# Two-step graph attention: part of step 1's q and k built ahead of the last mask of step 0, the first guess of tile 1 moved up, and the count and the exponentials of step 1 exchanged

**Profiler page.** The page is one execution under the profiler, slowest core; times in us unless marked ns, Lnnn a source line. Parts: engine busy times, 40 slices in busy tenths (PEclk is TensorE's granted clock), DMA queues, the critical chain, the costliest instruction groups (busy, mean ns, idle before and its releaser), DMA issues.

```text
span 1935.0 us, 25962 instructions
## 1 busy us (share of the span) xinstructions
PE 1606.3 (83%) x8028; PEld 1194.9 (62%) x8028; DVE 1687.0 (87%) x3998; ACT 1376.8 (71%) x1555; POOL 1212.0 (63%) x2426
## 2 busy tenths in 40 slices
PE   6789999899999899986839939776997799799973
PEld 3467777676767677775326727554765576576763
DVE  6799999899999999982638989999988988999888
ACT  4488888688888788881458728665886687687851
POOL 0466666466666466650268838765887688788861
PEclk9889999899999999997869969987998899899986
DMA  6255555454555455534022202221222222122212
GB/s 230 88 175 175 183 183 183 133 177 171 177 172 181 141 181 183 184 138 147 1 87 91 93 0 93 94 87 40 93 77 76 90 91 94 58 95 77 89 71 77
DMA packets 67240, 231.08 MB, mean 119 GB/s; under 512 B 6672, under 2 KB 28368, under 8 KB 62160
## 3 DMA queue, kind: packets, MB, share of 16 engines
q1 hardware_dynamic: 61824, 161.50, 25.6%
q10 hardware_dynamic: 5200, 67.29, 9.3%
HBM read 216.45 MB, written 12.32 MB: 118 GB/s over the span
## 4 chain that ended last, share of the span: by engine, by line
PE 28%; POOL 26%; DVE 25%; issue 11%; ACT 8%; ACTq 1%; DMA 1%; DVEq 1%; POOLq 0%
PE ps_adj L482 9%; PE ps_turn L458 6%; PE ps_att L469 5%; DVE small L1097 4%; PE ps_logits L434 4%; POOL g L873 4%; DVE bufs L1053 3%; DVE below L1091 3%; ACT probs_t L668 2%; DVE bufs L1254 2%; POOL g L916 2%; PE ps_logits L423 2%; ACT unused L646 1%; DVE window L1112 1%; DVE small L1111 1%
## 5 line engine op out<-in xcount | busy, mean ns | idle before, releaser
L458 PE MATMUL ps_turn<-eye_sb,bufs 128*128 128x128 f32 x2048 | 325.4, 306 | 263.2 <-DVE bufs L1254 196.0
L668 ACT ACTIVATE probs_t<-ps_turn 128x512 f32<-128x512 f32 x512 | 286.6, 597 | 302.5 <-PE ps_turn L458 291.5
L458 PEld LDWEIGHTS ps_turn<-eye_sb,bufs 128*128 128x128 f32 x2048 | 242.4, 153 | 348.5 <-DVE bufs L1254 206.9
L469 PE MATMUL ps_att<-probs_t,xa 128*128 128x256 f32 x1920 | 429.9, 382 | 1.4 <-ACT probs_t L668 1.4
L469 PEld LDWEIGHTS ps_att<-probs_t,xa 128*128 128x128 f32 x1920 | 360.0, 190 | 90.9 <-issue 42.4
L1091 DVE SCALAR_TENSOR_TENSOR below<-bufs,top_of 128x4096 f32<-128x4096 f32 x65 | 291.4, 4484 | 68.8 <-POOLq L920 59.9
L1097 DVE MAX8 small<-below 128x8 f32<-128x256 f32 x1040 | 345.7, 411 | 0.0
L1053 DVE TENSOR_SCALAR_CACHE_REDUCE bufs<-ps_logits 128x1024 f32<-128x1024 f32 x256 | 301.6, 1212 | 14.2 <-PE ps_logits L434 13.2
L1254 DVE SCALAR_TENSOR_TENSOR bufs<-bufs,tests 128x4096 f32<-128x4096 f32 x64 | 286.6, 4478 | 19.1 <-remote 14.0
L434 PE MATMUL ps_logits<-k_sb,q_sb 64*128 64x512 f32 x1024 | 264.1, 633 | 3.3 <-DVE bufs L1053 2.8
L634 ACT ACTIVATE bufs<-bufs,neg_max 128x2048 f32<-128x2048 f32 x128 | 254.6, 1993 | 4.8 <-DVE neg_max L1059 4.8
(11 more groups left out here) (239 smaller groups left out, 2080.4 us busy)
## 6 DMA issues: line engine op xcount, KB each, us to landing
adj_buf<-adj_t SPq DMA_DIRECT2D x256, 512.0 KB, 4.4
xf<-adj ACTq DMA_DIRECT2D x32, 2048.0 KB, 7.6
z_sum<-z_pair SPq DMA_DIRECT2D x30, 128.0 KB, 1.8
xa<-x SPq DMA_DIRECT2D x8, 256.0 KB, 5.4
probs_t<-x SPq DMA_DIRECT2D x1, 2048.0 KB, 11.4
x_shifted<-probs_t SPq DMA_DIRECT2D x1, 2048.0 KB, 6.9
xa_next<-fin SPq DMA_DIRECT2D x16, 128.0 KB, 2.0
xf_next<-fin SPq DMA_DIRECT2D x16, 128.0 KB, 2.1
```

The costliest lines, as they stand in the source:

```text
L458: mm = pe.transpose(ps_turn[:, f % 2, j * P:(j + 1) * P], bufs[:, buf, blk * P:(blk + 1) * P], eye_sb[:])
L469: mm = pe.matmul(ps_att[:, 0:2 * P], xa[:, j, :], probs_t[:, j, :], start=(j == 0), stop=(j == NT - 1))
L668: act.activation(probs_t[:, 4 * f:4 * f + 4, par * P:(par + 1) * P], ps_turn[:, f % 2, :].rearrange("p (j i) -> p j i", i=P), ACT.Copy).th ...
```

**Old kernel.**

| Quantity | Before |
|---|---|
| median time of 3 runs | 1935.23 us |
| profiled execution, its own time | 1936.8 us |
| its span | 1935.0 us |
| granted TensorE clock, mean | 0.927 of full speed |
| VectorE busy | 1687.0 us (87% of the span) |
| TensorE matmul busy | 1606.3 us (83%) |
| ScalarE busy | 1376.8 us (71%) |
| GpSimd busy | 1212.0 us (63%) |

**Task.**

```
h = relu(layernorm(x));  R = adj + I, each row divided by its sum
Z = 0;  Xf = h;  Xa = h
for n in range(2):
    q = Xa @ W1.T @ W2.T;  k = Xa @ W3.T           # 64 columns each
    probs = softmax(q @ k.T)                       # 4096 x 4096
    keep, in every row, the largest probs until their sum reaches 0.9
    A = kept probs / their sum
    Xf = R @ Xf;  Xa = A @ Xa
    Z = Z + Xf @ U1[n].T + Xa @ U2[n].T
out = x + layernorm(h + Z) * ln_g + ln_b
```

**Patch.** In step 0, after the attention products of tile 30 and in front of the turn of tile 31, TensorE and ScalarE now build groups 0 to 4 of step 1's q and k. Their rows come from a second copy of the new Xa, loaded into buffer 0, and the turned rows go to buffer 1, both free by then. Groups 5 to 7 are built after the last finish of step 0, without waiting for the reload of `xa`; the last two tiles are read from `fin`. In step 1 q and k now come from one product with the joined weights `wqk`, in place of one with `wq2` and one with `wk2`; the second copy of q is made by ScalarE (groups 0 to 4) or VectorE (groups 5 to 7). The part of `first_guess` that needs only the maximum becomes `shape_of`. At the start of both steps GpSimd makes the first guess of tile 1 in front of the second guess of tile 0. In the main loop of step 1 ScalarE makes `count_again` of the next tile in front of the exponentials of the tile after it, and GpSimd makes `last_guess` in front of `first_guess`.

```diff
...
             return fill_of_turn(step, min(2 * p + 2, NT - 1)) + NB
-        guess_order = ([(0, t, m) for t in range(NT) for m in range(GUESSES[0])] +
-                       [(1, 0, 0), (1, 0, 1), (1, 0, 2), (1, 1, 0), (1, 1, 1)] +
-                       [(1, t + late, m) for t in range(NT) for late, m in ((2, 0), (1, 2), (2, 1)) if t + late < NT])
+        guess_order = ([(0, 0, 0), (0, 1, 0), (0, 0, 1)] +
+                       [(0, t + late, m) for t in range(NT) for late, m in ((1, 1), (2, 0)) if t + late < NT] +
+                       [(1, 0, 0), (1, 1, 0), (1, 0, 1), (1, 0, 2), (1, 1, 1)] +
+                       [(1, t + late, m) for t in range(NT) for late, m in ((1, 2), (2, 0), (2, 1)) if t + late < NT])
         guess_count = {one: i + 1 for i, one in enumerate(guess_order)}
         def passes(step, t):
...
                         load_adj(step, p + 1, range(AB, AC))
                     if p + 2 < PAIRS:
                         load_adj(step, p + 2, range(AB))
+                    if step == 0 and p == PAIRS - 1:
+                        sp.wait_ge(turn_full, fill_of_turn(0, NT - BUFS) + NB)
+                        sp.wait_ge(stored, stored_before(0, PAIRS - 2))
+                        sp.dma_start(xa_again[:, 0:(MOST - 2) * D],
+                                     xa_dram[:, 0:MOST - 2, :].rearrange("p t d -> p (t d)")).then_inc(again_most, 16)
                     if p > 0 and (step == 0 or p < PAIRS - 1):
                         store(step, p - 1)
                     if step == 1:
...
                     load_adj(1, 0, range(AB))
                     sp.wait_ge(stored, stored_before(0, PAIRS - 1))
+                    sp.dma_start(xa_again[:, (MOST - 2) * D:MOST * D],
+                                 xa_dram[:, MOST - 2:MOST, :].rearrange("p t d -> p (t d)")).then_inc(again_pair, 16)
                     sp.wait_ge(rows_summed, NT)
                     sp.dma_start(xf[:, 0:MOST, :], xf_dram[:, 0:MOST, :]).then_inc(xf_most_loaded, 16)
                     sp.wait_ge(att_done, PAIRS)
...
         @block.tensor
         def _(pe):
-            pe.wait_ge(loaded_w, 16 * 5)
+            pe.wait_ge(loaded_w, 16 * 6)
             pe.wait_ge(consts, 6)
             for half in range(2):
                 mm = pe.matmul(ps_att[:, half * DA:(half + 1) * DA], w1_sb, w2t_sb, start=True, stop=True)
             mm.then_inc(wq_ready, 1)
-            def build_qk(step):
-
-                for g in range(NB):
+            def rows_of(step, tile):
+
+                if step == 0:
+                    return xa[:, tile, :], xa_top[:, bass.ts(tile, D)]
+                if tile < MOST:
+                    return xa_again[:, bass.ts(tile, D)], again_top[:, bass.ts(tile, D)]
+                return fin[:, 0, tile - MOST, D:2 * D], fin_top[:, bass.ds((2 * (tile - MOST) + 1) * D, D)]
+
+            def build_qk(step, groups):
+
+                for g in groups:
                     n = NB * step + g
                     if step == 0:
                         pe.wait_ge(normed, g + 1)
                     if step == 0 and g == 0:
-                        pe.wait_ge(w_ready, 1)
+                        pe.wait_ge(w_ready, 2)
                     if step == 1 and g == 0:
-                        pe.wait_ge(xa_most_loaded, 16)
+                        pe.wait_ge(again_most, 16)
+                        pe.wait_ge(turn_free, fill_of_turn(0, NT - 1))
+                        pe.wait_ge(adj_copied, PAIRS)
+                        pe.wait_ge(logits_taken, NC * NT)
+                    if step == 1 and g == BEFORE_LAST:
                         pe.wait_ge(turn_free, FILLS)
                     if step == 1 and g == NB - 1:
-                        pe.wait_ge(xa_last_loaded, 16)
+                        pe.wait_ge(again_pair, 16)
+                        pe.wait_ge(fin_ready, 4 * PAIRS)
                     turn_x(step, g)
                     for j in range(G):
-                        rows = xa_top[:, bass.ts(G * g + j, D)]
-                        mm = pe.matmul(ps_att[:, 0:D], rows, rows, start=(g == 0 and j == 0),
-                                       stop=(g == NB - 1 and j == G - 1))
-                    if g > 0:
+                        top = rows_of(step, G * g + j)[1]
+                        mm = pe.matmul(gram_sum, top, top, start=(g == 0 and j == 0),
+                                       stop=(g == NB - 1 and j == G - 1), skip_group_check=True)
+                    if g > groups[0]:
                         product(n - 1)
-                mm.then_inc(gram_ready, 1)
-                product(NB * step + NB - 1)
+                if groups[-1] == NB - 1:
+                    mm.then_inc(gram_ready, 1)
+                product(NB * step + groups[-1])
             def gram_of_keys(step):
...
                 if n >= 2:
                     pe.wait_ge(q_copied, n - 1)
                     pe.wait_ge(k_copied, n - 1)
+                if n >= NB + 2 and n - 2 < NB + BEFORE_LAST:
+                    pe.wait_ge(q_twice, n - NB - 1)
+                if n >= NB:
+                    pe.matmul(ps_logits[:, n % 2, 0:BANK], wqk[:].rearrange("p a b -> p (a b)"), x_turned(n), start=True,
+                              stop=True).then_inc(qk_ready, 1)
+                    return
                 for w, weight in enumerate((wq2, wk2)):
                     mm = pe.matmul(ps_logits[:, n % 2, w * BANK:(w + 1) * BANK], weight[:].rearrange("p a b -> p (a b)"),
-                                   x_t[n % 2], start=True, stop=True)
+                                   x_turned(n), start=True, stop=True)
                 mm.then_inc(qk_ready, 1)
             def logits_of(step, t, chunks=range(NC)):
...
                     mm.then_inc(turn_full, 1)
             for step in range(STEPS):
-                build_qk(step)
+                build_qk(step, range(NB) if step == 0 else range(BEFORE_LAST, NB))
                 gram_of_keys(step)
                 pe.wait_ge(q_copied, NB * (step + 1))
+                pe.wait_ge(q_twice, NB * step)
                 pe.wait_ge(k_copied, NB * (step + 1))
                 logits_of(step, 0, range(0, 2))
                 moments_of(step)
...
                 pe.wait_ge(att_copied, PAIRS * (step + 1) - 1)
                 for f in range(NB):
                     att_of_fill(step, NT - 2, f)
+                if step == 0:
+                    build_qk(1, range(BEFORE_LAST))
+                    pe.wait_ge(xt_copied, NB + BEFORE_LAST)
                 turn(step, NT - 1, lambda f: att_of_fill(step, NT - 1, f))
                 att_of_fill(step, NT - 1, NB - 2)
                 att_of_fill(step, NT - 1, NB - 1).then_inc(att_done, 1)
...
                     root_x(1)
                     act.wait_ge(wq_ready, 1)
                     act.activation(wq2[:].rearrange("p a b -> p (a b)"), ps_att[:, 0:2 * DA], ACT.Copy).then_inc(w_ready, 1)
+                    act.activation(wqk[:, 0, :], ps_att[:, 0:DA], ACT.Copy).then_inc(w_ready, 1)
                 take_x(start)
                 if step == 0:
                     square_x(3)
                     root_x(2)
                     load_rows(0)
                 for n in range(start, end):
-                    g, i = n - start, n % 2
+                    g, i = n - NB * step, n % 2
                     cols = bass.ts(g, BANK)
                     act.wait_ge(qk_ready, n + 1)
-                    act.activation(q_sb[:, cols], ps_logits[:, i, 0:BANK], ACT.Copy).then_inc(q_copied, 1)
+                    q_rows = slice(0, P if step == 0 else DA)
+                    act.activation(q_sb[q_rows, cols], ps_logits[q_rows, i, 0:BANK], ACT.Copy).then_inc(q_copied, 1)
                     if n + 1 < end:
                         take_x(n + 1)
+                    if step == 1 and g < BEFORE_LAST:
+                        keys, part = keys_of(g)
+                        act.activation(q_sb[DA:2 * DA, cols], ps_logits[0:DA, i, 0:BANK], ACT.Copy).then_inc(q_twice, 1)
+                        act.activation(keys, ps_logits[DA:2 * DA, i, 0:BANK], ACT.Copy, accum_out=part).then_inc(k_copied, 1)
                     if step == 0:
                         keys, part = keys_of(g)
                         act.activation(keys, ps_logits[halves[g % 2], i, BANK:2 * BANK], ACT.Copy, accum_out=part)\
...
                         copy_att(step, p - 1)
                     if step == 0 and t + 1 < NT:
                         evaluate(step, t + 1)
+                    if step == 1 and t + 1 < NT:
+                        count_again(step, t + 1)
                     if t + 2 < NT:
                         exp_of(step, t + 2)
                     if step == 0:
                         sum_rows(t)
-                    if step == 1 and t + 1 < NT:
-                        count_again(step, t + 1)
                     if step == 1 and t + 2 < NT:
                         evaluate(step, t + 2)
                     if t == 0:
...
                     if odd and p > 0:
```

(71 more changed lines are left out.)

**Outcome.** The kernel now needs 5.0% more time.

The kernel became slower: 2031.91 us (4 runs, 2027.64 to 2037.67) against 1934.87 us before, a ratio of 1.050 (95% interval 1.047 to 1.053). The profiled execution took 2031.6 us. VectorE's busy time is as before (1686.5 us against 1687.0), so the 97 us are waits.

What follows compares the result with a forecast made beforehand. VectorE was taken to bound the kernel inside the steps and to starve at the step change. The terms summed as 1935 - 19 - 14 - 2 - 12 = 1888 us, with 1866 to 1910 us holding it 8 times in 10.

Steps and rivals of the forecast that it cites:

- Five of the eight groups of step 1's q and k built early: Step change: five groups fill the hole ahead of tile 31's turn, q done near 917 in place of 935.5, about 19 us saved.
- The last finish of step 0: End of step 0: the five early groups were estimated to hold tile 31's turn back by about 4 us.
- Tile 1's early first guess in step 1: Start of step 1: nearly all of VectorE's 15.59 us wait for tile 1's last guess should go, 14 us saved.
- The same move in step 0: Start of step 0: tile 1's first guess moved up gains perhaps 2 us.
- These early parts: Step change and the starts of both steps: savings of 19, 14 and 2 us, 35 us in all.
- The main loop: Step 1's main loop: last guess some 4 us sooner; 12 of VectorE's 31 us of waits kept as gain, ScalarE's wait growing.
- The way to a slower kernel: Step 1's main loop: ScalarE's first-guess wait grows over 3 us a tile, costing some 60 us, near 1960; slower by over 0.2%: 0.05.

**Why the prediction was wrong.**

The main cause is the new order of step 1's main loop, both swaps together, which costs 122.7 us; the prediction had put it at a gain of 12. GpSimd now makes the first guess for tile t + 2 behind the last guess for tile t + 1, where ScalarE has nothing left to do and waits for it: 94.4 us in all for the guess and 107.3 us for the density, the values that GpSimd works out behind the guess and whose exponentials ScalarE takes between the two passes of its evaluation. With these waits ScalarE's loop becomes longer than VectorE's, and what ScalarE delivers late holds up TensorE's turning of tiles, the logits behind it and VectorE. The new loop order alone, put into the kernel before, took 2054.3 us (a single run) against 1931.6; with everything else of the change kept and the loop put back, the kernel took 1909.3 us.

The two swaps crossed, with all else of the change in place (ScalarE's is the count of the next tile ahead of the exponentials of the tile after it, GpSimd's the last guess ahead of the first):

| us | ScalarE: exponentials, then count | ScalarE: count, then exponentials |
|---|---|---|
| GpSimd: first guess, then last guess | 1909.3 | 1977.9 |
| GpSimd: last guess, then first guess | 2184.8 | 2031.9 |

Point by point:

- Five of the eight groups of step 1's q and k built early, forecast at 19 us: right. The last q copy ended at 915.1 us in place of 935.5, and tile 0's search began 17.4 us sooner (963.43 against 980.82). The last finish of step 0 came 4.4 us later, where 4 were forecast for the groups; but step 0's last search already began 1.7 us later (860.87 against 859.15), so the groups themselves account for some 2.7.
- Tile 1's early first guess in step 1, forecast at 14 us: VectorE's wait for tile 1's last guess fell from 15.59 us to 0.33 in the whole change, but not by this alone. With the loop put back, where the count stands behind the exponentials again, 5.06 us of it remained, so the early guess itself gave 10.5.
- The same move in step 0, forecast at 2 us: wrong in sign. VectorE did not wait ahead of tile 1's search there; it waited 5.04 us ahead of tile 0's, and GpSimd now works on tile 1 before tile 0's second guess. That wait became 7.36 us and tile 0's search began 2.2 us later (84.29 against 82.08). In the kernel with the new loop order alone, which lacks this move, the wait is 4.80 us.
- These early parts together gave 22.3 us of run time, where 35 were forecast. In the profiled executions of that kernel and of the one before, tile 2's search starts 29.5 us sooner (1014.43 against 1043.92), and the loop behind it takes 4.8 us longer (834.6 against 829.8).
- The main loop, forecast at a gain of 12 us: wrong, and this is the step that failed. The prediction read that VectorE waits 31.2 us for last guesses, that an earlier count would remove part of it, and that ScalarE's own wait for the first guess, 53.8 us, would grow by so little that 12 us of the gain stay. VectorE's wait for last guesses did fall, from those 31.2 us to 9.9. What failed is that ScalarE's waits were taken to cost only 19 of those 31 us. They rose from 55.7 us (53.8 for the guess, 1.9 for the density) to 201.7 us (94.4 and 107.3), and VectorE got a new wait of 132.3 us for logits. The loop from tile 2's search to the last went from 829.8 to 944.0 us.
- The way to a slower kernel that the prediction named is ScalarE's loop becoming longer than VectorE's, because its wait for the first guess grows by over 3 us a tile; the kernel had a chance of 0.05 of being slower at all. The longer loop is what happened, but not by that condition: the wait for the first guess grew by 40.6 us, 1.4 in each of the loop's 29 turns, and the wait for the density by 105.4 us, 3.6 a turn. The price was some 60 us, 1960 us in all; the loop's order cost 122.7 us. Missing in that price was the second wait. The density comes out of the same chain after the guess, and in the new order its last operations fall on VectorE's mask and next search. In one turn two of them took 4.46 and 4.51 us, and ScalarE stood 6.80 us between its two passes.
- How ScalarE's loop could have been read beforehand. In a turn of the kernel before, count to count, ScalarE's timeline reads:

```profile
1422.30 3.70 ACT L659 ACTIVATE unused<-bufs,point 128x4096 uint8<-128x4096 f32 x1
...
1429.99 0.20 ACT L642 ACTIVATE point<-expo 128x1 f32<-128x1 f32 x1 [3.90 <-POOLq L854]
...
1448.37 3.71 ACT L659 ACTIVATE unused<-bufs,point 128x4096 uint8<-128x4096 f32 x1 [0.51 <-POOLq L890]
```

Of these 26.1 us, 4.4 are waits for guesses; ScalarE's own work and TensorE's pace in the copies make the other 21.7. In a turn of the loop after (1455.59 to 1487.44 us) ScalarE takes 31.9 us, of which 9.5 are the two waits and 22.3 the rest. VectorE's usual turn before is 25 to 27 us. So ScalarE has some 3 to 5 us a turn for waits, less 1.3 us of finish copies in every second turn, and the new order spends 9.5. Adding up one turn of ScalarE's loop would have shown how little there was to give; the sum of waits over the stretch did not.
- The density wait is not the whole of it. With the exponentials that need the density moved behind ScalarE's second pass, that wait was 32.3 us and the time 1996.8 us, 35 us better than the whole change. The wait for the first guess had grown to 123.9 us, from 91.0 in the same stretch.
- Each swap alone sets one engine's order against the other's. ScalarE's without GpSimd's took 1977.9 us: GpSimd waits 103.5 us for exponentials that ScalarE makes later than before, the last guess waits behind that, and VectorE waits 94.2 us for the last guess. GpSimd's without ScalarE's took 2184.8 us: GpSimd waits 180.1 us for counts, the first guess waits behind that, and ScalarE waits 316.7 us for the first guess (both from 1060 to 1990 us). So the swaps can't be judged one by one: ScalarE's costs 68.7 us in one order of GpSimd and gains 152.9 in the other.

The stall of GpSimd's small operations beside VectorE's long ones is in the trace before too:

```profile
1433.27 4.48 DVE L1254 SCALAR_TENSOR_TENSOR bufs<-bufs,tests 128x4096 f32<-128x4096 f32 x1
1433.44 4.44 POOL L913 TENSOR_SCALAR g<-g 128x1 f32<-128x1 f32 x1
1440.57 4.49 DVE L1091 SCALAR_TENSOR_TENSOR below<-bufs,top_of 128x4096 f32<-128x4096 f32 x1 [2.81 <-POOLq L920]
```

A step of the last guess started beside a mask of 4.48 us and took 4.44 us, and VectorE then waited 2.81 us for that guess. So part of the very wait that the change aimed at was such a stall. The Trainium skill, "SBUF — State Buffer", section "SBUF: two separate sides", says that VectorE and GpSimd share a port pair as an exclusive lock, taken by a VectorE operation with two SBUF inputs against a GpSimd operation that reads SBUF. The trace agrees: the mask and the first operation of the search, each with two SBUF inputs, stretch operations of 0.3 to 0.4 us to 4.46 and 4.51 us. No run here changed those operations, so that the lock itself is the reason was not tried.

How much each of ScalarE's two waits would cost with the other wholly removed stays open: with both swaps in place no run took away the wait for the first guess alone, and the run on the density left 32.3 us of that wait.

**What to carry to other kernels.**

When a chain of small operations feeds an engine, ask which long operation of that engine covers the chain; moving another chain in front of it can turn covered time into a wait in every turn. Before reordering for the longest wait of the busiest engine, add up one turn of the next engine's loop: here ScalarE, busy 71% of the time, had only 3 to 5 us of slack in a turn. Two swaps made on two engines belong in one test of all four combinations.

**What the runs showed that was not expected.**

- GpSimd's four last operations to the density took 1.4 us a tile before (means of 391, 301, 375 and 358 ns) and 5.4 us after (684, 2222, 1116 and 1393 ns), in the main loop of step 1, without any change to them: only their place beside VectorE's operations had changed. At the same time the first operation of the next guess, which had met those stalls before, fell from a mean of 3593 ns to 1505 ns. ScalarE had waited only 1.7 us in all for that next guess. The eleven operations of the last guess, which VectorE waits for, went from 6.2 us a tile to 3.6. The stalls had moved from these two chains to one that ScalarE waits for.
- The loop has several rhythms. After one of the long searches of 40 us and more a turn usually takes 24 to 26 us, since the other engines have caught up; soon after it is back at 32 to 34 us. With GpSimd's order put back alone most turns take 28.8 us, and VectorE waits for the last guess 23 times.
- The mean granted clock of TensorE fell as the kernel got longer: 0.931 at 1909.3 us, 0.927 before the change, 0.905 at 2031.9 us and 0.878 at 2184.8 us, with matmul busy times of 1600.4 to 1627.7 us. The matmul busy time moved by 27 us in all, against 275 us of run time, so a lower clock can account for a small part of the loss at most.
